# Early norms by Newton steps, a first scale for w1, sums of squares for w2 and w3

## The chip, the cores and the metric

The kernel runs on one core of a Trainium2 chip. The metric is the device time of one execution in microseconds. Its engines are PE (TensorE: matrix products, with weight loads listed apart), DVE (VectorE), ACT (ScalarE), POOL (GpSimd, which here also issues the indirect DMAs) and SP (SyncE, which issues the plain DMAs). Each runs its own list of instructions in order and waits on semaphores.

## The reference, cut to what matters

```python
h = take(W.T, x)                                   # 4 x 512 tokens, 128 features
h = h + ssm_block(layernorm(h))                    # s_t = tanh(A s_{t-1} + B x_t); y = Wo(sigmoid(Wg C s + bg) * C s) + bo
h = h + moe(layernorm(h))                          # top-1 of 8 experts, plus a shared expert
# expert:  y = w2[e] (silu(w1[e] x) * w3[e] x) ;  shared: sw2 gelu(sw1 x)
```

w1, w2 and w3 hold 8 experts of 128 x 512 values each. The recurrence runs over 512 positions.

## The kernel before, in words

All 2048 tokens stand as 16 tiles of 128 rows, in 8 pairs of tiles. The program has five stages.

**Gather and first norm.** POOL gathers each tile's embedding rows with an indirect DMA (line 341). For each pair DVE computes mean and variance (lines 740 to 746, all in the helper `statistics`), POOL raises the variance to the power -0.5 (`rstd`, line 349), DVE normalises (line 750), PE transposes both tiles into a PSUM bank (line 412, `turn_pair`), and DVE copies them to `x_in` (line 768). POOL's list interleaves the two jobs: from the fourth pair on, two gathers, then the root of the pair two before.

**The scan.** The recurrence is cut into chunks of 16 positions that run side by side, each warmed up over 40 earlier positions, so it takes 56 steps. In a step PE adds the input product (line 425) and the state product (line 427) in one bank, and ACT takes the tanh (line 627) that the next state product needs. The first 16 steps need one new tile each, so a pair of tiles serves two steps. PE's transposes of pair n+1 stand in its list behind step 2n.

**Splitting the weights, beside the scan.** The expert products use float16 weights as a high and a low half. Both need a power-of-two scale from the largest magnitude of each of six weight matrices. DVE finds the largest magnitudes as the weights land (line 754; w1, w3 and w2 in 24 parts of 128 x 512), all six in one chain: PE transposes the row maxima behind step 32 (`MAX_STEP`, line 432), DVE reduces them and makes a diagonal (lines 786 and 787), PE spreads it behind step 34 (line 435), and DVE forms the scales (lines 790 to 804). From step 38 (`HIGH_STEP`) ACT makes one eighth of a high half of w3 (line 637) or w2 (line 639) behind each tanh. DVE makes all halves of sw1, sw2, gate and w1 (lines 810 and 811), then the low halves of w3 (line 817).

**Attention, second norm, shared expert.** `gate`, `kept`, `up` and `down` on PE; gelu and the high half of the activations on ACT (lines 667 and 672); the low half on DVE (line 885, `act_low_half`). The eight low halves of w2 stand in DVE's list between eight of these. PE sorts the tokens by expert; POOL then gathers the 20 blocks of rows (line 371).

**Experts.** 20 blocks of 128 rows, software pipelined, one expert each (lines 587, 600 and 612 on PE), scatter-added to the output by POOL (line 378).

The order of instructions on each engine is written out by hand, and so are the semaphores. `then_wait` makes DVE wait for its own last instruction.

Of the kernel before, what the change touches and what calls it, by code (L numbers as in the profile page):

```python
# [32 lines left out]
P = 128  # L33
BATCH, SEQ = 4, 512
EXPERTS, INNER = 8, 512
# [17 lines left out]
MAX_STEP = 32  # L53
HIGH_STEP = MAX_STEP + 6
# [4 lines left out]
WEIGHTS = 6  # L59
BLOCKS = TILES + EXPERTS - 1  # L60
# [46 lines left out]
def build(nc, tok, consts, places, emb, sq, bg, bo, gate, w1, w3, w2, sw1, sw2, out, x_rows):  # L107
    with ExitStack() as ctx:
# [24 lines left out]
        part_max = sb("part_max", [P, 3, PARTS])  # L133
        max_rows = sb("max_rows", [P, WEIGHTS])
        max_col = sb("max_col", [WEIGHTS, 1])
        max_diag = sb("max_diag", [WEIGHTS, WEIGHTS])
# [19 lines left out]
        rstd = sb("rstd", [P, TILES])  # L156
# [66 lines left out]
        def xblk(k):  # L223
# [15 lines left out]
            sem(n) for n in ("max_ready", "max_turned", "diag_ready", "max_spread", "scales_ready"))  # L239
        w_high, sh_split, w_split = sem("w_high"), sem("sh_split"), sem("w_split")  # L240
# [94 lines left out]
        def _(pool):  # L335
            pool.wait_ge(tok_in, 16)

            for n in range(PAIRS + 2):
                if n < PAIRS:
                    for t in pair_tiles(n):  # L340
                        pool.indirect_dma_start(out=emb_rows[:, t, :], out_offset=None, in_=emb,  # L341
                                                in_offset=bass.IndirectOffsetOnAxis(ap=tok_sb[:, t:t + 1], axis=0),
                                                ).then_inc(gathered[n], 16)
                if n >= 2:
                    t0 = pair_tiles(n - 2)[0]
                    if n == 2:
                        pool.wait_ge(small_in, 80)
                    pool.wait_ge(var_ready, n - 1)
                    pool.tensor_tensor(rstd[:, t0:t0 + 2], vareps[:, t0:t0 + 2], cst[:, C_POW:C_POW + 2], ALU.pow  # L349
                                       ).then_inc(rstd_ready, 1)  # L350
# [51 lines left out]
        def _(pe):  # L402
# [16 lines left out]
            for i in range(STEPS):  # L419
# [10 lines left out]
                if i == MAX_STEP:  # L430
                    pe.wait_ge(max_ready, 1)
                    pe.transpose(bank[5][0:WEIGHTS, 0:P], max_rows[:], ident).then_inc(max_turned, 1)
                if i == MAX_STEP + 2:
                    pe.wait_ge(diag_ready, 1)
                    pe.matmul(bank[6][:, 0:WEIGHTS], ones[0:WEIGHTS, :], max_diag[:], start=True, stop=True
                              ).then_inc(max_spread, 1)
# [187 lines left out]
        def _(act):  # L624
            for i in range(STEPS):
                act.wait_ge(pre_ready, i + 1)
                act.activation(states[:, (i + 1) * COLS:(i + 2) * COLS], bank[i % 2][:, 0:COLS], ACT.Tanh  # L627
                               ).then_inc(state_ready, 1)

                j = i - HIGH_STEP  # L630
                if 0 <= j < 2 * EXPERTS:
                    if j == 0:
                        act.wait_ge(scales_ready, 1)
                    e = j % EXPERTS
                    cols = slice(e * INNER, (e + 1) * INNER)
                    if j < EXPERTS:
                        act.activation(w3_hl[:, 0, cols], w3_sb[:, cols], ACT.Copy, scale=scale[:, 1:2]).then_inc(w_high, 1)  # L637
                    else:
                        act.activation(w2_hl[:, e * IC:(e + 1) * IC, 0, :],  # L639
                                       w2_sb[:, cols].rearrange("i (c d) -> i c d", d=P), ACT.Copy, scale=scale[:, 2:3]).then_inc(w_high, 1)  # L640
# [81 lines left out]
        def _(dve):  # L722
# [33 lines left out]
            def greatest_part(j):  # L756
                dve.wait_ge(w_in[j], 16)
                return greatest(part_max[:, j // PARTS, j % PARTS:j % PARTS + 1],
                                (w1_sb, w3_sb, w2_sb)[j // PARTS][:, part(j)])

            for s in range(PAIRS + 2):
                if 0 <= s - 2:
                    n = s - 2
                    dve.wait_ge(rstd_ready, n + 1)
                    normalise(norm_rows, emb_rows, meanvar, rstd, pair_tiles(n), n, norm_ready)
                    p0 = pair_tiles(n)[0]
                    dve.wait_ge(norm_turned, n + 1)
                    dve.tensor_copy(x_at[:, p0:p0 + PPP, :, PADK:XB],
                                    bank[2 + n % 2][:, 0:PC].rearrange("h (p b c) -> h p b c", p=PPP, b=BATCH)
                                    ).then_inc(x_ready, 1)  # L770
                if s < PAIRS:
                    dve.wait_ge(gathered[s], 32)
                    statistics(emb_rows, stats, meanvar, vareps, pair_tiles(s), var_ready)
                if s == 1:
                    dve.wait_ge(wgc_done, 1)
                    dve.tensor_copy(wgc[:], bank[4][:, 0:P]).then_inc(wgc_ready, 1)
            dve.wait_ge(sh_weights_in, 32)
            greatest(max_rows[:, 3:4], sw1_sb[:])
            greatest(max_rows[:, 4:5], sw2_sb[:])
            greatest(max_rows[:, 5:6], gate_sb[:])  # L780
            for j in range(3 * PARTS):
                ins = greatest_part(j)
            then_wait(ins)
            dve.tensor_reduce(max_rows[:, 0:3], part_max[:], AX.X, ALU.max).then_inc(max_ready, 1)
            dve.wait_ge(max_turned, 1)
            then_wait(dve.tensor_reduce(max_col[:], bank[5][0:WEIGHTS, 0:P], AX.X, ALU.max))
            dve.tensor_scalar(max_diag[:], ident[0:WEIGHTS, 0:WEIGHTS], max_col[:], None, ALU.mult).then_inc(diag_ready, 1)

            dve.wait_ge(max_spread, 1)
            then_wait(dve.tensor_copy(max_all[:], bank[6][:, 0:WEIGHTS]))  # L790
            then_wait(dve.tensor_scalar(max_exp[:], max_all[:].bitcast(I32), 0x7F800000, None, ALU.bitwise_and))
            then_wait(dve.tensor_scalar(max_exp_in[:], max_exp[:], float(97 << 23), float(167 << 23), ALU.max, ALU.min))
            then_wait(dve.tensor_scalar(scale_i[:], max_exp_in[:], -1.0, float(268 << 23), ALU.mult, ALU.add))
            then_wait(dve.tensor_scalar(unscale_i[:], scale_i[:], -1.0, float(254 << 23), ALU.mult, ALU.add))

            dve.tensor_scalar(silu_in, unscale[:, 0:1], 1 / X_SCALE, None, ALU.mult)
            dve.tensor_scalar(prod_scale, scale[:, 0:1], 2.0 ** -29 / X_SCALE, None, ALU.mult)
            dve.tensor_scalar(gelu_in, unscale[:, 3:4], 1 / X_SCALE, None, ALU.mult)
            dve.tensor_scalar(act_scale, scale[:, 3:4], 2.0 ** -7, None, ALU.mult)
            dve.tensor_tensor(inv_w1w3[:], unscale[:, 0:1], unscale[:, 1:2], ALU.mult)  # L800
# [21 lines left out]
            def w3_low(j):  # L822
                cols = slice(j * INNER, (j + 1) * INNER)
                low_part(w3_hl[:, 1, cols], w3_hl[:, 0, cols], w3_sb[:, cols], 1, j)
# [6 lines left out]
            for j in range(EXPERTS - 4):  # L831
                w3_low(j)
# [225 lines left out]
```

## Time and profile before

| | us |
|---|---|
| median of 3 runs | 213.08 |
| lowest and highest | 211.31, 214.35 |
| the profiled execution's own time | 211.55 |
| its span | 209.7 |

| engine | busy us | share of the span |
|---|---|---|
| PE | 150.2 | 72% |
| DVE | 138.1 | 66% |
| ACT | 91.8 | 44% |
| POOL | 83.3 | 40% |

Times in the rows are microseconds from the start of the span; the profiled execution's own time is 1.85 us longer than its span. The share of busy time is an average over five stages with different limits, so a stage is read from its own stretch: which engine the others wait for there, and how long one of its instructions takes.

### The profile page before, as it was taken

Reading aid. Unit: us, or ns where it says so; the run is one execution under the profiler, and the core shown is the slowest. Engines: PE = TensorE matmul, PEld = TensorE weight load, DVE = VectorE, ACT = ScalarE, POOL = GpSimd, SP = SyncE. Lnnn points to the kernel's source line nnn. Section 1 sums busy time; section 2 is a strip of 40 time slices with the busy share of each in tenths; the row PEclk is TensorE's granted clock in tenths of the full one; section 3 lists DMA queues with packets and bytes.
Section 4 is the critical chain, followed back from the end, with each engine's and each line's share of the span. In section 5 each row is a group of like instructions: output and inputs, shape, how many; then the busy total and the mean of one; then the engine's idle time right before and its main releaser. Section 6 shows DMA issues by size and latency. Waiting matters only on the chain.

```text
span 209.7 us, 3175 instructions
## 1 busy us (share of the span) xinstructions
PE 150.2 (72%) x998; PEld 106.1 (51%) x998; DVE 138.1 (66%) x363; ACT 91.8 (44%) x199; POOL 83.3 (40%) x80
## 2 busy tenths in 40 slices
PE   0158899888888789587169932366999999999610
PEld 0046786566666477343046611065477776776410
DVE  0366668995998689958939831033488888887710
ACT  2002113333699357679424422031866666555300
POOL 4788839000000023300017777500036666665550
PEclk9999999999999999958856975559999999999975
DMA  5545359930000001210001132213004222223240
GB/s 164 170 138 149 91 165 305 386 129 0 2 3 0 0 3 70 81 50 3 0 2 45 48 100 63 39 11 146 7 0 38 29 25 28 25 28 31 25 41 0
DMA packets 9955, 13.83 MB, mean 66 GB/s; under 512 B 1936, under 2 KB 4752, under 8 KB 9936
## 3 DMA queue, kind: packets, MB, share of 16 engines
q1 hardware_dynamic: 5904, 9.91, 14.2%
q0 software_dynamic: 4032, 3.67, 11.5%
q8 instruction: 11, 0.18, 0.4%
q14 instruction: 8, 0.07, 0.1%
HBM read 10.17 MB, written 3.41 MB: 65 GB/s over the span
## 4 chain that ended last, share of the span: by engine, by line
PE 44%; ACT 15%; DVE 12%; POOL 11%; another core or an unknown queue 7%; issue 7%; DMA 1%; POOLq 0%; ACTq 0%
PE bank L587 12%; PE bank L427 8%; POOL emb_rows L341 7%; PE bank L612 6%; ACT states L627 5%; PE bank L530 4%; PE bank L476 4%; PE bank L600 4%; ACT bank L667 3%; ACT w_hl L637 2%; ACT states L672 2%; POOL rstd L349 2%; ACT w_hl L639 2%; PE bank L425 2%
## 5 line engine op out<-in xcount | busy, mean ns | idle before, releaser
L378 POOL DMA_INDIRECT out<-out_blk,row_of x20 | 31.1, 1557 | 36.7 <-DVE out_blk L1017 36.7
L627 ACT ACTIVATE states<-bank 128x128 f32<-128x128 f32 x56 | 15.5, 277 | 43.1 <-PE bank L427 31.2
L427 PE MATMUL bank<-states,sq_sb 128*128 128x128 f32 x112 | 29.7, 352 | 5.4
L587 PE MATMUL bank<-w_hl,xblk_t 128*128 x120 | 29.1, 380 | 1.0 <-issue 1.0
L427 PEld LDWEIGHTS bank<-states,sq_sb 128*128 128x128 f32 x112 | 19.4, 217 | 14.3 <-ACT states L627 14.2
L425 PE MATMUL bank<-x_in,sq_sb 128*128 128x128 f32 x112 | 25.4, 313 | 1.3 <-issue 0.7
L530 PE MATMUL bank<-sw_hl,states 128*128 128x128 f16 x128 | 16.9, 248 | 11.3 <-issue 11.1
L360 POOL TENSOR_TENSOR rstd<-vareps,cst 128x2 f32<-128x2 f32 x8 | 5.5, 690 | 47.4 <-DVE vareps L746 47.4
L885 DVE SCALAR_TENSOR_TENSOR w_sb<-bank,factor,states 128x512 f16<-128x512 f32 x16 | 11.8, 745 | 18.2 <-ACT states L672 11.5
L667 ACT ACTIVATE bank<-bank,factor 128x512 f32<-128x512 f32 x16 | 10.7, 674 | 27.3 <-remote 14.5
L476 PE MATMUL bank<-x_ffn,sw_hl 128*128 128x512 f16 x48 | 16.5, 467 | 7.9 <-DVE w_sb L885 7.9
L425 PEld LDWEIGHTS bank<-x_in,sq_sb 128*128 128x128 f32 x112 | 19.9, 223 | 1.8 <-issue 1.7
L530 PEld LDWEIGHTS bank<-sw_hl,states 128*128 128x128 f16 x128 | 12.3, 113 | 16.2 <-issue 14.9
L707 ACT ACTIVATE w_sb<-bank,factor 128x512 f32<-128x512 f32 x20 | 13.7, 687 | 12.7 <-PE bank L587 12.6
L991 DVE SCALAR_TENSOR_TENSOR w_sb<-bank,factor,w_sb 128x512 f32<-128x512 f32 x20 | 15.0, 751 | 5.5 <-ACT w_sb L707 3.2
L341 POOL DMA_INDIRECT emb_rows<-emb,tok_sb x16 | 15.8, 985 | 6.1 <-issue 3.9
L612 PE MATMUL bank<-w_hl,w_sb 128*128 x160 | 16.5, 246 | 2.2 <-DVE out_blk L1017 2.2
L371 POOL DMA_INDIRECT w_sb<-x_rows,row_in x16 | 15.7, 983 | 4.9 <-issue 4.9
L587 PEld LDWEIGHTS bank<-w_hl,xblk_t 128*128 128x128 f16 x120 | 11.4, 98 | 11.1 <-issue 1.4
L530 PE MATMUL bank<-sw_hl,w_sb 128*128 128x128 f16 x64 | 14.3, 250 | 1.3 <-issue 1.3
L612 PEld LDWEIGHTS bank<-w_hl,w_sb 128*128 128x128 f16 x160 | 13.0, 98 | 3.5 <-issue 2.6
L754 DVE TENSOR_REDUCE part_max<-w_sb 128x1 f32<-128x512 f32 x24 | 14.3, 675 | 0.0
(132 smaller groups left out, 270.2 us busy)
## 6 DMA issues: line engine op xcount, KB each, us to landing
w_sb<-w SPq DMA_DIRECT2D x24, 256.0 KB, 6.3
x_rows<-norm SPq DMA_DIRECT2D x4, 256.0 KB, 2.3
out<-attn_out SPq DMA_DIRECT2D x4, 256.0 KB
sw_sb<-sw SPq DMA_DIRECT2D x2, 256.0 KB
cst<-consts SPq DMA_DIRECT2D x1, 420.0 KB
sq_sb<-sq SPq DMA_DIRECT2D x1, 384.0 KB
out<-out_blk,row_of POOLq DMA_INDIRECT x20
emb_rows<-emb,tok_sb POOLq DMA_INDIRECT x16
```

What stands on the lines that cost most here:

```text
L341: pool.indirect_dma_start(out=emb_rows[:, t, :], out_offset=None, in_=emb, in_offset=bass.IndirectOffsetOnAxis(ap=tok_sb[:, t:t + 1], axis=0),
L371: pool.indirect_dma_start(out=xblk(k), out_offset=None, in_=x_rows, in_offset=bass.IndirectOffsetOnAxis(ap=row_in[:, k:k + 1], axis=0),).t ...
L378: pool.indirect_dma_start(out=out, out_offset=bass.IndirectOffsetOnAxis(ap=row_of[:, k:k + 1], axis=0), in_=out_blk[k % RING][:], in_offse ...
L425: pe.matmul(by_batch(pre), bt, x_at[:, p, :, PADK - shift:XB - shift], start=True, stop=False)
L427: pe.matmul(pre, at, states[:, i * COLS:(i + 1) * COLS], start=False, stop=True).then_inc(pre_ready, 1)
L476: mm = pe.matmul(ups[n % UPS][:], sw1_hl[:, a, i * P:(i + 1) * P], x_ffn[:, b, g * GC:(g + 1) * GC], start=(j == 0), stop=(j == 2))
L530: mm = pe.matmul(bank[2 + g % 2][:, t * P:(t + 1) * P], (act_hi, act_lo)[a][:, g, i, t * P:(t + 1) * P], sw2_hl[:, b, i * P:(i + 1) * P], ...
L587: mm = pe.matmul(hb[:], xblk_t[:, k % 3, b * P:(b + 1) * P], w[:, bass.ds(e * INNER + a * EXPERTS * INNER, INNER)], start=(j == 0), stop=( ...
L612: mm = pe.matmul(bank[6][:, 0:width], (prod_hi, prod_lo)[a][:, u, i * P:(i + 1) * P], w[:, bass.ds(at_i, width)], start=(i == 0 and a == 0 ...
L627: act.activation(states[:, (i + 1) * COLS:(i + 2) * COLS], bank[i % 2][:, 0:COLS], ACT.Tanh).then_inc(state_ready, 1)
L667: act.activation(ups[n % UPS][:], ups[n % UPS][:], ACT.Gelu, scale=gelu_in).then_inc(gelu_done, 1)
L991: dve.scalar_tensor_tensor(out=prod[:, u, :], in0=bank[2 + u][:], scalar=prod_scale, in1=silu[:, u, :], op0=ALU.mult, op1=ALU.mult).then_i ...
```

## The change

- **First norms.** POOL issues all 16 gathers before anything else. The roots of pairs 0 to 3 are computed on DVE, two pairs at a time, by a bit trick and three Newton steps (`inverse_root`); those of pairs 4 to 7 stay on POOL, behind the gathers (4 and 5 together, 6, 7). The copy of a transposed pair to `x_in` moves from DVE to ACT (`bring`), behind the tanh of an even step.
- **Scales in two groups.** The largest magnitudes of w1, sw1, sw2 and gate go through the chain of transposing and spreading first (steps 18 and 20); DVE then makes both halves of the small matrices and the high half of w1. For w3 and w2, ACT computes row sums of squares behind the tanh of steps 14 to 29 (`Square` with a running sum, `part_sum`); DVE reduces them, halves the exponent as a bound of the root, and a second chain follows (steps 31 and 33). w1's low half is cut in three pieces that stand between the steps of that chain.
- **High and low halves.** ACT's high halves of w3 and w2 start at step 35 instead of 38. All of their low halves on DVE stand ahead of attention, five of w2 ahead of the test of the chunks and three behind it.

```diff
-MAX_STEP = 32
-HIGH_STEP = MAX_STEP + 6
+EARLY = ((0, 1), (2, 3))
+LATER = ((4, 5), (6,), (7,))
+SQUARE_STEP = 14
+MAX_STEPS = (18, 31)
+HIGH_STEP = 35
...
         def _(pool):
...
+            for n in range(PAIRS):
+                for t in pair_tiles(n):
+                    pool.indirect_dma_start(out=emb_rows[:, t, :], out_offset=None, in_=emb,
...
+            for k, pairs in enumerate(LATER):
+                ts = slice(pair_tiles(pairs[0])[0], pair_tiles(pairs[-1])[1] + 1)
+                pool.wait_ge(var_ready, k + 1)
+                pool.tensor_tensor(rstd[:, ts], vareps[:, ts], cst[:, C_POW:C_POW + 2 * len(pairs)], ALU.pow
+                                   ).then_inc(rstd_ready, 1)
...
+                for b, (at_step, group) in enumerate(zip(MAX_STEPS, (FIRST, SECOND))):
+                    n = group.stop - group.start
+                    if i == at_step:
+                        pe.wait_ge(max_ready, b + 1)
+                        pe.transpose(bank[5][0:n, 0:P], max_rows[:, group], ident).then_inc(max_turned, 1)
+                    if i == at_step + 2:
+                        pe.wait_ge(diag_ready, b + 1)
+                        pe.matmul(bank[6][:, 0:n], ones[0:n, :], max_diag[b][0:n, 0:n], start=True, stop=True
+                                  ).then_inc(max_spread, 1)
...
         def _(act):
+            def bring(n):
+                p0 = pair_tiles(n)[0]
+                act.wait_ge(norm_turned, n + 1)
+                act.activation(x_at[:, p0:p0 + PPP, :, PADK:XB],
+                               bank[2 + n % 2][:, 0:PC].rearrange("h (p b c) -> h p b c", p=PPP, b=BATCH), ACT.Copy
+                               ).then_inc(x_ready, 1)
+            bring(0)
             for i in range(STEPS):
                 act.wait_ge(pre_ready, i + 1)
                 act.activation(states[:, (i + 1) * COLS:(i + 2) * COLS], bank[i % 2][:, 0:COLS], ACT.Tanh
                                ).then_inc(state_ready, 1)
+                if i % PPP == 0 and i // PPP + 1 < PAIRS:
+                    bring(i // PPP + 1)
+                j = i - SQUARE_STEP
+                if 0 <= j < 2 * PARTS:
+                    act.wait_ge(w_in[PARTS + j], 16)
+                    if j >= 1:
+                        act.wait_ge(squared, j)
+                    act.activation(attn_out[:, 0:4, :].rearrange("q t d -> q (t d)"), (w3_sb, w2_sb)[j // PARTS][:, part(j)],
+                                   ACT.Square, accum_out=part_sum[:, j // PARTS, j % PARTS:j % PARTS + 1]).then_inc(squared, 1)
                 j = i - HIGH_STEP
                 if 0 <= j < 2 * EXPERTS:
                     if j == 0:
-                        act.wait_ge(scales_ready, 1)
+                        act.wait_ge(scales_ready, 2)
...
+            def inverse_root(y, x, ts):
+                y, x, a, b = (v[:, ts] for v in (y, x, gain_a, gain_b))
+                then_wait(dve.tensor_scalar(half_bits[:, ts], x.bitcast(I32), 1, None, ALU.logical_shift_right))
+                then_wait(dve.tensor_scalar(y.bitcast(I32), half_bits[:, ts], -1.0, float(RSQRT_SEED), ALU.mult, ALU.add))
+                for _ in range(3):
+                    then_wait(dve.scalar_tensor_tensor(out=a, in0=y, scalar=-0.5, in1=x, op0=ALU.mult, op1=ALU.mult))
+                    then_wait(dve.tensor_tensor(b, a, y, ALU.mult))
+                    then_wait(dve.scalar_tensor_tensor(out=y, in0=b, scalar=1.5, in1=y, op0=ALU.add, op1=ALU.mult))
...
+            then_wait(dve.tensor_scalar(w1_hl[:, 0, :], w1_sb[:], scale_of(W1), None, ALU.mult))
+            dve.wait_ge(squared, 2 * PARTS)
+            then_wait(dve.tensor_reduce(max_rows[:, SECOND], part_sum[:], AX.X, ALU.max))
+            root = max_rows[:, SECOND].bitcast(I32)
+            then_wait(dve.tensor_scalar(sum_bits[:], root, 1, None, ALU.logical_shift_right))
+            dve.tensor_scalar(root, sum_bits[:], 1.0, float(ROOT_BIAS), ALU.mult, ALU.add).then_inc(max_ready, 1)
...
+            w1_low(slice(0, 3 * INNER))
+            turned_greatest(1, 2)
+            w1_low(slice(3 * INNER, 6 * INNER))
+            powers_of_two(1, SECOND)
...
+            w1_low(slice(6 * INNER, 8 * INNER)).then_inc(w_split, 1)
...
+            for j in range(EXPERTS):
                 w3_low(j)
+            for j in range(EXPERTS - 3):
+                w2_low(j)
...
-            for j in range(EXPERTS - 4, EXPERTS):
-                w3_low(j)
+            for j in range(EXPERTS - 3, EXPERTS):
+                w2_low(j)
...
                 act_low_half(n)
-                if n - 5 in range(EXPERTS):
-                    w2_low(n - 5)
```

The place where POOL's list begins, before and now (names: `emb_rows` the gathered rows, `rstd` the inverse roots):

```order
L341 DMA emb_rows<-emb,tok_sb 128x128 x6
L349 ISA
L349 TENSOR_TENSOR rstd<-vareps,cst 128x2
L341 DMA emb_rows<-emb,tok_sb 128x128 x2
L349 TENSOR_TENSOR rstd<-vareps,cst 128x2
L341 DMA emb_rows<-emb,tok_sb 128x128 x2
```

```order
L351 DMA emb_rows<-emb,tok_sb 128x128 x16
L358 ISA
L358 TENSOR_TENSOR rstd<-vareps,cst 128x4
L358 TENSOR_TENSOR rstd<-vareps,cst 128x2 x2
L364 TENSOR_TENSOR emb_rows<-emb_rows,bo_sb 128x512 x4
```

The roots no longer stand between gathers; the first root on POOL stands behind the sixteenth gather.

DVE's list now, from the first group's high half of w1 to the scales of w3 and w2 (names: `part_sum` the sums of squares, `w_hl` the halves; what a row waits for stands in brackets):

```order
L878 TENSOR_SCALAR w_hl<-w_sb,scale_i 128x4096
L881 TENSOR_REDUCE max_rows<-part_sum 128x2 [waits squared,dve_step]
L883 TENSOR_SCALAR sum_bits<-max_rows 128x2 [waits dve_step]
L884 TENSOR_SCALAR max_rows<-sum_bits 128x2 [waits dve_step]
L887 SCALAR_TENSOR_TENSOR w_hl<-w_sb,scale_i,w_hl 128x1536
L834 TENSOR_REDUCE max_col<-bank 2x1 [waits max_turned]
L835 TENSOR_SCALAR max_diag<-cst,max_col 2x2 [waits dve_step]
L887 SCALAR_TENSOR_TENSOR w_hl<-w_sb,scale_i,w_hl 128x1536
L840 COPY max_all<-bank 128x2 [waits max_spread]
L841 TENSOR_SCALAR max_exp<-max_all 128x2 [waits dve_step]
```

Four more small steps and three products follow before the scales are released. Two pieces of w1's low half stand inside the chain; before, the chain held none.

ACT's list now, at steps 13 to 15 and at steps 34 to 36:

```order
L647 ACTIVATE states<-bank 128x128 [waits pre_ready] x2
L657 ACTIVATE attn_out,part_sum<-w_sb 128x512 [waits w_in8]
L647 ACTIVATE states<-bank 128x128 [waits pre_ready]
L657 ACTIVATE attn_out,part_sum<-w_sb 128x512 [waits squared,w_in9]
```

```order
L647 ACTIVATE states<-bank 128x128 [waits pre_ready] x6
L667 ACTIVATE w_hl<-w_sb,scale_i 128x512 [waits scales_ready]
L647 ACTIVATE states<-bank 128x128 [waits pre_ready]
L667 ACTIVATE w_hl<-w_sb,scale_i 128x512
L647 ACTIVATE states<-bank 128x128 [waits pre_ready]
```

A tanh stands behind the first high half, and that one waits for the second group's scales.

## Rows read from the trace of the kernel before

**Rows 1.** Timeline, first norms: start us, us, engine, line, op, out<-in, xcount, idle before.

```profile
9.73 0.49 DVE L740 BATCH_NORM_STATS2 stats<-emb_rows 128x6 f32<-128x128 f32 x2 [1.93 <-DMA emb_rows<-emb,tok_sb]
10.91 0.66 DVE L750 TENSOR_SCALAR norm_rows<-emb_rows,meanvar,rstd 128x128 f32<-128x128 f32 x2
...
13.94 0.28 ACT L627 ACTIVATE states<-bank 128x128 f32<-128x128 f32 x1 [11.94 <-issue]
```

**Rows 2.** Chain of work that ended last, POOL's part: start us, us, what.

```profile
6.58 0.94 POOL emb_rows L341
...
9.08 0.94 POOL emb_rows L341
...
19.76 0.73 POOL rstd L349
...
22.97 0.73 POOL rstd L349
```

**Rows 3.** Timeline, steps of the scan on either side of 31.7 us.

```profile
28.97 0.28 ACT L627 ACTIVATE states<-bank 128x128 f32<-128x128 f32 x1 [1.71 <-PE bank L427]
...
30.13 0.28 ACT L627 ACTIVATE states<-bank 128x128 f32<-128x128 f32 x1 [0.88 <-PE bank L427]
30.31 0.64 PE L425 MATMUL bank<-x_in,sq_sb 128*128 128x128 f32 x2
...
32.28 0.39 PE L425 MATMUL bank<-x_in,sq_sb 128*128 128x128 f32 x2
...
33.98 0.28 ACT L627 ACTIVATE states<-bank 128x128 f32<-128x128 f32 x1 [0.58 <-PE bank L427]
```

**Rows 4.** Timeline, high halves on ACT behind the tanh.

```profile
54.77 0.71 ACT L637 ACTIVATE w_hl<-w_sb,scale_i 128x512 f16<-128x512 f32 x1
...
55.63 0.71 ACT L637 ACTIVATE w_hl<-w_sb,scale_i 128x512 f16<-128x512 f32 x1
```

**Rows 5.** Timeline, the chain of the scales: DVE's small steps, and the tanh beside them.

```profile
51.59 0.17 DVE L791 TENSOR_SCALAR max_exp<-max_all 128x6 int32<-128x6 int32 x1
...
51.80 0.17 DVE L792 TENSOR_SCALAR max_exp_in<-max_exp 128x6 int32<-128x6 int32 x1
...
52.03 0.28 ACT L627 ACTIVATE states<-bank 128x128 f32<-128x128 f32 x1 [0.68 <-PE bank L427]
```

**Rows 6.** Costliest groups: count | busy us, mean ns | idle. Then timeline: w1's low half.

```profile
L754 DVE TENSOR_REDUCE part_max<-w_sb 128x1 f32<-128x512 f32 x24 | 14.3, 675 | 0.0
...
58.53 4.48 DVE L811 SCALAR_TENSOR_TENSOR w_hl<-w_sb,scale_i,w_hl 128x4096 f16<-128x4096 f32 x1
```

**Rows 7.** By stretch: length, busy us (x count) of PE, PEld, DVE, ACT, POOL; PEclk, DMA.

```profile
14.00:28.00 14.00, 11.35 (x43) 9.37 (x44) 8.26 (x34) 2.43 (x9) 11.53 (x14) 1.00 0.44 126
28.00:31.70 3.70, 3.70 (x17) 3.29 (x15) 2.71 (x11) 0.83 (x3) 0.84 (x2) 1.00 0.57 169
53.00:65.00 12.00, 9.99 (x57) 7.30 (x56) 11.79 (x15) 10.84 (x27) 0.00 (x0) 1.00 0.01 2
...
86.00:89.70 3.70, 2.12 (x19) 1.12 (x18) 2.94 (x16) 2.25 (x7) 1.38 (x2) 0.97 0.19 71
89.80:93.10 3.30, 2.62 (x19) 1.30 (x18) 1.49 (x5) 2.70 (x6) 0.00 (x0) 0.50 0.21 79
...
195.30:199.00 3.70, 1.96 (x20) 1.40 (x18) 2.87 (x7) 1.19 (x2) 2.86 (x2) 1.00 0.19 18
```

**Rows 8.** Timeline, PE in the first of those two quiet stretches: its longest idle time.

```profile
87.20 0.44 PE L504 MATMUL bank<-cst,norm 128*128 128x128 f32 x2 [0.92 <-DVE x_ffn L879]
```

**Rows 9.** Timeline, shared expert: a low half of w2, gathers of blocks, the late gelu.

```profile
110.28 0.73 DVE L817 SCALAR_TENSOR_TENSOR w_hl<-w_sb,scale_i,w_hl 128x512 f16<-128x512 f32 x1
...
110.64 1.21 POOL L371 DMA_INDIRECT xblk<-x_rows,row_in  x1 [0.30 <-issue]
...
134.15 0.94 POOL L371 DMA_INDIRECT w_sb<-x_rows,row_in  x1 [0.30 <-issue]
138.14 0.66 ACT L667 ACTIVATE bank<-bank,factor 128x512 f32<-128x512 f32 x1 [9.35 <-remote]
```

More of the change, by code:

```diff
@@ L59 @@
 WEIGHTS = 6
+W1, SW1, SW2, GATE, W3, W2 = range(WEIGHTS)
+FIRST, SECOND = slice(0, 4), slice(4, 6)
+ROOT_BIAS = 127 << 22
 BLOCKS = TILES + EXPERTS - 1
@@ L754, in greatest @@
                 return dve.tensor_reduce(out_col, src, AX.X, ALU.max, apply_absolute_value=True)
-            def greatest_part(j):
-                dve.wait_ge(w_in[j], 16)
[L758 to L776, printed above, removed]
@@ new lines, in variance @@
+            def variance(pairs):
+                tiles = [t for n in pairs for t in pair_tiles(n)]
+                for n in pairs:
+                    dve.wait_ge(gathered[n], 32)
+                    for t in pair_tiles(n):
+                        ins = dve.bn_stats(stats[:, t, :], emb_rows[:, t, :])
+                then_wait(ins)
+                for t in tiles:
+                    ins = dve.bn_aggr(meanvar[:, t, :], stats[:, t, :])
+                then_wait(ins)
+                ts = slice(tiles[0], tiles[-1] + 1)
+                return dve.tensor_scalar(vareps[:, ts], meanvar[:, ts, 1], EPS, None, ALU.add), ts
@@ new lines, in normed @@
+            def normed(n):
+                if n >= 2:
+                    dve.wait_ge(norm_turned, n - 1)
+                normalise(norm_rows, emb_rows, meanvar, rstd, pair_tiles(n), n, norm_ready)
+            for pairs in EARLY:
+                ins, ts = variance(pairs)
+                then_wait(ins)
+                inverse_root(rstd, vareps, ts)
+                for n in pairs:
+                    normed(n)
+            dve.wait_ge(wgc_done, 1)
+            dve.tensor_copy(wgc[:], bank[4][:, 0:P]).then_inc(wgc_ready, 1)
@@ new lines, in scale_of, with unscale_of, split @@
+            def scale_of(c):
+                return scale[:, c:c + 1]
+            def unscale_of(c):
+                return unscale[:, c:c + 1]
+            def split(w, hl, c):
+                then_wait(dve.tensor_scalar(hl[:, 0, :], w[:], scale_of(c), None, ALU.mult))
+                return dve.scalar_tensor_tensor(out=hl[:, 1, :], in0=w[:], scalar=scale_of(c), in1=hl[:, 0, :],
+                                                op0=ALU.mult, op1=ALU.subtract)
+            dve.wait_ge(sh_weights_in, 32)
@@ new lines, in _ @@
+            greatest(max_rows[:, SW1:SW1 + 1], sw1_sb[:])
+            greatest(max_rows[:, SW2:SW2 + 1], sw2_sb[:])
+            greatest(max_rows[:, GATE:GATE + 1], gate_sb[:])
+            for j in range(PARTS):
+                dve.wait_ge(w_in[j], 16)
+                ins = greatest(part_max[:, j:j + 1], w1_sb[:, part(j)])
+            then_wait(ins)
+            dve.tensor_reduce(max_rows[:, W1:W1 + 1], part_max[:], AX.X, ALU.max).then_inc(max_ready, 1)
+            turned_greatest(0, 4)
```

112 lines of the change are left out of this document (51 added, 61 removed).

## The prediction

> **What bounds the kernel now.** I read the chain of waits first. Up to 32 us it runs through POOL and DVE: gather, root, normalise, transpose, and only then a step of the scan. From 32 us to 70 us it is the scan alone, PE and ACT taking turns, 56 steps in all. After that PE sets the pace, with gelu on ACT and the gathers of blocks as its late partners. So three things can move the end: when the scan gets its inputs, how long a step takes, and what happens in the shared expert.
>
> The first norms: POOL's root of one pair starts 3.20 us after that of the pair before it (19.76 and 22.97, [rows 2]), because two gathers of some 1.25 us each (6.58 to 9.08 in two) stand between. A pair feeds two steps, so the early scan goes at 1.6 us a step on average, while a step that waits for nothing takes 1.16 (28.97 to 30.13, [rows 3]).
>
> The clock: the page shows a granted clock of 1.00 in 14 to 28 us, but the durations say otherwise. The same input product takes 0.64 us at 30.31 and 0.39 at 32.28 [rows 3], and the free step falls from 1.16 to 0.86. I read that as the lower level, 1.2 GHz, up to about 31.7 and 2.4 GHz from there. In 14 to 28 PE was busy 11.35 of 14 us and the clock stayed low; in 28 to 31.7 it was busy throughout, and then rose [rows 7].
>
> The weight work beside the scan is off the chain: with a cast behind each tanh, casts start 0.86 us apart [rows 4], the step without one. The one place where it shows is the chain of the scales, where a tanh waited 0.68 for PE instead of 0.58 [rows 5, 3].
>
> **The change, part by part.** The sum is against the profiled execution, 211.55 us; the median of the runs, 213.08, lies 1.5 above it, within their spread. About 2% is what a measurement here can tell from no change: 208.8 to 217.3.
>
> *First norms: -2.0.* Pairs 0 and 1 share one root. Their statistics begin at 9.73 and pair 0 was normalised at 10.91 [rows 1]. In its place come four aggregations instead of two and eleven dependent small steps; such steps follow each other at 0.21 (51.59 to 51.80, [rows 5]), so 11 x 0.205 = 2.24 later, and the first tanh at 16.2 instead of 13.94. After that the inputs no longer hold the scan much: all sixteen gathers follow one another, the last is issued near 22 (6.58 is the fourth, and twelve more at 1.25 to 1.3 follow), and the root of pairs 4 and 5 stands behind it at some 22.6 to 23.4. I allow waits of 0.6 at pair 2 and 0.4 at pair 4. The copy to `x_in` moves to ACT, into the 0.88 that it waits for PE in such a step [rows 3]; a cast of twice its columns takes 0.71 [rows 4]. Steps come closer together, PE has fewer gaps, and I let the clock rise at 25 to 28 us. Step 14 then has its tanh at 31.9, where it was at 33.98. Bounds: 0, if the clock rises as late as before; -3.3, if no pair waits.
>
> *Sixteen squares on ACT: +0.8.* They stand behind the tanh of steps 14 to 29. The nearest row is the cast: same 128 x 512, 0.71 us, free [rows 4]. The square reads the same and also carries a running sum, which no row shows. A step leaves ACT 0.58 us between tanhs, and casts fit it by overlapping with the tanh ahead; anything over the cast goes into the step in full. I take 0.05 each. Bounds: 0, and 0.28 each (as if it took another tanh's time) = 4.4.
> The Trainium skill, "ScalarE: Activation LUTs", section "What ACT_TABLE_LOAD costs", gives 186 ns plus 0.833 per element with immediate operands and some 93 ns more for each pointer operand; the square has no pointer scale and the cast has one, so by that page the square is the shorter and this term is 0, and the sum 0.8 less. The cast's 0.71 agrees with it.
>
> *Scale chains: +1.7.* The first (step 18) has what it needs about 1 us early: eight maxima of 0.675 [rows 6] behind the last norm. In the second, the squares end 0.95 after tanh 29. DVE's three steps take 0.6; a piece of 1536 columns of w1's low half takes 4.48 x 1536/4096 = 1.7 [rows 6]; maximum and diagonal 0.5; then 1.7 again, then eight small steps, 1.6. The scales come out 7.1 us after tanh 29. The first cast, behind tanh 35, could start 6.05 after it. So ACT waits 1.0, tanh 36 stands behind that cast, and PE behind tanh 36; before that PE itself waits 0.7 for the diagonal at step 33, with the scan's products behind it. Bounds: 0 (the low half beside the scan is cheaper than its row) and 2.2 (both waits come after a longer square).
>
> *The clock in these waits: +6.5.* This is the largest term and the least certain. Two waits within 3 us leave PE busy for about 2 of 3.7 us. In 86 to 89.7 PE was busy 2.12 of 3.70, with no idle time longer than 0.92 [rows 8], and behind it the granted clock is 0.50 (89.8 to 93.1) [rows 7]. Against that, in 195.3 to 199 it was busy 1.96 of 3.70 and the clock stayed at 1.00 [rows 7]. If it falls, steps go at 1.16 with PE busy some 81%, as in 14 to 28, where it never rose: so I let it stay low until attention. Seventeen steps x (1.16 - 0.855) = 5.2, and one stretch of attention like that of 89.8 to 93.1, where PE was busy 2.62 us [rows 7] and at the upper level would need half, 1.3. Bounds: 0 and 8.
>
> *High and low halves.* Casts three steps sooner, in the same place: 0. The low halves on DVE, 0.73 each at most [rows 9], follow casts 0.86 apart, so the test of the chunks, behind thirteen of them, is ready near step 48 and is needed at step 53; three small products replace four at the start of attention: 0. If the casts slip by 4 us this cover is gone, and step 54 waits.
>
> *Low halves out of the shared expert: -0.4.* A gather of blocks takes 0.94 us alone and 1.21 beside a low half (110.64, 134.15) [rows 9]. Eight such low halves leave DVE. A late gelu, which waited 9.35 us for PE, comes only after the last gather (138.14); if four gathers get 0.27 shorter, it comes 1.1 sooner. But the low halves end long before it, and the activations' own low halves remain on DVE. Bounds: -1.1 and 0.
>
> Sum: -2.0 + 0.8 + 1.7 + 6.5 - 0.4 = +6.6, so 211.55 + 6.6 = **218.2**.
>
> **The rivals.**
>
> *A, the forecast:* the clock falls in the waits and stays low to the end of the scan. For it: 86 to 89.7, and 14 to 28. Against: 195.3 to 199. Its own range is 216 to 221.5, from the bounds of the other terms and 1.5 for the median. Chance 0.46.
>
> *B, the clock holds, or comes back within a few steps.* Then the waits cost their 1.7 and at most three slow steps, 0.9: 211.55 - 2.0 + 0.8 + 1.7 - 0.4 = 211.7, up to 212.6. The point that decides is whether PE's gaps of 0.7 and 1.0 count as idle enough. For it: 195.3 to 199. Range 209.5 to 215. Chance 0.38.
> [...]
>
> *C, faster:* the squares are free, the pieces of w1's low half are done in time, so the second chain makes no wait, and the norms reach their bound. 211.55 - 3.3 - 1.1 = 207.1, and 208.5 with a small wait left. It decides at the first cast: if the scales are out within 6 us of tanh 29, nothing is lost there. Against it: two pieces of 1.7 stand inside the chain whatever else happens. Chance 0.10.
>
> *D, the clock falls already in the squares.* If a square costs 0.2 or more over the step, PE's share in each falls from 83% (9.99 of 12 in 53 to 65, [rows 7]) to about two thirds, for fourteen us. Then the slow steps begin some eighteen earlier: 18 x 0.3 = 5.4 more, less the 0.8 and part of the waits that slow steps hide: 222 to 224. Chance 0.06.
>
> That the change doesn't do what it says can hardly be: the instructions stand where it puts them.
>
> **How the numbers follow.** The likeliest case gives 218.2; its own range is 216 to 221.5. Below it lies B, from 209.5. A and B together hold 0.84, and their tails reach a little beyond: 209.8 to 221.5 should hold eight in ten. Slower by over 2%, above 217.3: some 0.37 of A, all of D, and a little of B, 0.44. Faster, below 208.8: most of C, 0.09. Within: the rest, 0.47.
>
> **What would show it.** The first tanh at 16.2 and tanh 14 near 32. Tanhs 0.86 to 0.91 apart under the squares. A first cast that waits about 1 us for the scales, and a PE idle time of about 0.7 before the spreading at step 33. Behind these, tanhs 1.16 apart and input products of 0.64 us for A; 0.86 and 0.39 for B. The scan's last tanh some 5 us later in A than in B. In the shared expert, gathers of 0.94 from the first on, and the last gelu of the slow stretch 0.4 sooner in its distance from the scan's end. The forecast is wrong if the clock holds, if a square costs much over a cast, or if the shared expert, whose slow stretch ends with the last gather, changes by several us for a reason that these rows don't show.

## The result, and the profile after

The changed kernel takes 219.13 us (median of 10 executions) and the kernel before 213.07 (10); the ratio is 1.029, 95% interval 1.024 to 1.034: slower. The profiled execution took 218.30 us, its span 216.4, 6.7 more than before. Comparisons leave out disturbed executions, those over 1.5% above the fastest of their kernel; without them the median of the changed kernel is 218.52, and the experiments' times below are medians of those that are left.

Where the 6.7 us of the profiled executions lie, and what the prediction gave each part:

| stretch | before | after | difference | predicted |
|---|---|---|---|---|
| start to tanh 14 | 33.98 | 37.34 | +3.36 | -2.0 |
| tanh 14 to tanh 55 | 35.65 | 37.22 | +1.57 | +0.8 +1.7 +5.2 |
| tanh 55 to the first gather of a block | 39.68 | 39.41 | -0.27 | +1.3 |
| first gather of a block to the second block's turn on PE | 36.31 | 38.45 | +2.14 | -0.4 |
| from there to the end | 64.08 | 63.98 | -0.10 | 0 |

The sum came out where it was forecast, 6.7 against 6.6, but not from its terms, so that the two agree is luck. First, the scan's beginning. Timeline of the changed kernel (start us, us, engine, line, op, out<-in, xcount, idle before):

```profile
12.51 0.16 DVE L792 SCALAR_TENSOR_TENSOR gain_a<-rstd,vareps 128x4 f32<-128x4 f32 x1
12.70 0.16 DVE L793 TENSOR_TENSOR gain_b<-gain_a,rstd 128x4 f32<-128x4 f32 x1
...
16.62 0.28 ACT L647 ACTIVATE states<-bank 128x128 f32<-128x128 f32 x1 [1.37 <-issue]
...
17.23 0.64 PE L436 MATMUL bank<-states,sq_sb 128*128 128x128 f32 x2
...
18.46 0.16 DVE L794 SCALAR_TENSOR_TENSOR rstd<-gain_b,rstd 128x4 f32<-128x4 f32 x1 [0.56 <-DVE gain_b L793]
...
19.16 0.16 DVE L792 SCALAR_TENSOR_TENSOR gain_a<-rstd,vareps 128x4 f32<-128x4 f32 x1 [0.54 <-DVE rstd L794]
...
19.88 0.28 ACT L647 ACTIVATE states<-bank 128x128 f32<-128x128 f32 x1 [2.44 <-remote]
...
21.77 0.94 POOL L351 DMA_INDIRECT emb_rows<-emb,tok_sb  x1 [0.30 <-issue]
...
25.53 0.28 ACT L647 ACTIVATE states<-bank 128x128 f32<-128x128 f32 x1 [5.38 <-remote]
```

Tanh 0 came at 16.62 (16.2 had been predicted), and the first root's steps are 0.2 us apart. Then, from about 17.7 on, nothing that follows something else is on time. DVE's next steps, the same instructions, are 0.7 apart. Tanh 1 starts 2.0 us after the end of the product it needs, and tanh 2 at 25.53, where it had been 17.37. Only POOL's gathers go on at 1.25, to the last at 21.77; after them all is quick again. I call this a hold-up.

The same picture stands in the shared expert. Busy time by stretch, changed kernel (length; busy us and count of PE, PEld, DVE, ACT, POOL; PEclk, DMA, GB/s), then the same stage of the kernel before:

```profile
17.70:25.50 7.80, 1.38 (x5) 0.79 (x4) 2.02 (x11) 0.28 (x1) 3.80 (x5) 1.00 0.52 147
...
123.20:142.20 19.00, 4.69 (x17) 1.57 (x16) 2.16 (x3) 1.81 (x3) 11.85 (x13) 0.56 0.28 62
```

```profile
17.70:25.50 7.80, 6.58 (x26) 5.64 (x27) 4.55 (x20) 1.11 (x4) 6.49 (x8) 1.00 0.38 106
120.40:138.10 17.70, 5.32 (x27) 2.02 (x26) 2.53 (x4) 2.53 (x4) 11.32 (x12) 0.59 0.27 63
```

Little but POOL is busy in the three slow rows. The kernel before has no hold-up in its first norms, where roots stand between the gathers [rows 2], but has one in the shared expert; its late gelu [rows 9] I had taken to be waiting for PE, though the row names no engine (`remote`). Timeline of that stage, changed kernel:

```profile
113.97 1.03 POOL L380 DMA_INDIRECT xblk<-x_rows,row_in  x1 [19.64 <-DVE row_of L1032]
...
122.79 0.95 POOL L380 DMA_INDIRECT w_sb<-x_rows,row_in  x1 [0.30 <-issue]
...
126.03 0.26 PE L541 MATMUL bank<-sw_hl,states 128*128 128x128 f16 x1 [1.81 <-issue]
...
126.76 0.27 PE L541 MATMUL bank<-sw_hl,states 128*128 128x128 f16 x1 [0.35 <-issue]
...
133.85 0.66 ACT L697 ACTIVATE bank<-bank,factor 128x512 f32<-128x512 f32 x1 [10.12 <-remote]
...
137.76 0.95 POOL L380 DMA_INDIRECT w_sb<-x_rows,row_in  x1 [0.30 <-issue]
...
142.34 0.66 ACT L697 ACTIVATE bank<-bank,factor 128x512 f32<-128x512 f32 x1 [7.22 <-remote]
```

It begins near the eighth gather and ends 3.5 us after the last was issued (138.7); gelus come 10.12 and 7.22 late.

Last, the scan between. ACT's timeline, changed kernel, and PE's row at step 33:

```profile
45.14 0.28 ACT L647 ACTIVATE states<-bank 128x128 f32<-128x128 f32 x1
45.31 0.62 ACT L657 ACTIVATE attn_out<-w_sb 128x512 f32<-128x512 f32 x1
45.83 0.19 ACT L657 ACTIVATION_READ_ACCUMULATOR attn_out<-w_sb 128x1 f32 x1
45.99 0.28 ACT L647 ACTIVATE states<-bank 128x128 f32<-128x128 f32 x1
...
55.10 0.28 ACT L647 ACTIVATE states<-bank 128x128 f32<-128x128 f32 x1 [1.14 <-PE bank L436]
55.95 0.28 ACT L647 ACTIVATE states<-bank 128x128 f32<-128x128 f32 x1 [0.58 <-PE bank L436]
57.20 0.72 ACT L667 ACTIVATE w_hl<-w_sb,scale_i 128x512 f16<-128x512 f32 x1 [0.97 <-DVE factor L896]
57.83 0.26 ACT L647 ACTIVATE states<-bank 128x128 f32<-128x128 f32 x1
58.66 0.28 ACT L647 ACTIVATE states<-bank 128x128 f32<-128x128 f32 x1
```

```profile
54.04 0.38 PE L446 MATMUL bank<-max_diag,cst 2*128 2x2 f32 x2 [0.39 <-DVE max_diag L835]
```

A step with a square takes 0.85, as without one: the square is 0.62 and a short read of the sum, 0.19, follows. PE waits 0.39 for the diagonal behind step 33, so the next tanh has 0.56 more idle time than its neighbours (1.14 and 0.58), and the first cast waits 0.97. Behind them steps go on at 0.83 to 0.86: here the clock did not fall.

### The profile page after: what moved, and what is told of

The parts are those of the page before. It is cut to its first block, busy times and chain, and to the rows that moved or that the text cites. A ratio compares the mean times of both kernels' runs of the same rounds, so it can differ in the third digit from the quotient of the medians.

```text
span 216.4 us, 3243 instructions
## 1 busy us (share of the span) xinstructions
PE 147.5 (68%) x1001; PEld 103.3 (48%) x1001; DVE 130.6 (60%) x370; ACT 104.0 (48%) x239; POOL 78.6 (36%) x75
## 4 chain that ended last, share of the span: by engine, by line
PE 44%; DVE 18%; ACT 16%; issue 13%; POOL 3%; DMA 1%; another core or an unknown queue 1%; DVEq 0%; ACTq 0%
PE bank L598 12%; PE bank L541 7%; PE bank L623 6%; ACT attn_out L657 5%; PE bank L487 4%; PE bank L611 4%; PE bank L436 4%; ACT states L647 3%; PE bank L434 2%; ACT w_hl L667 2%; ACT w_hl L669 2%; ACT bank L697 2%; DVE w_hl L887 2%; POOL emb_rows L351 1%; DVE stats L770 1%
## 5 line engine op out<-in xcount | busy, mean ns | idle before, releaser
L436 PE MATMUL bank<-states,sq_sb 128*128 128x128 f32 x112 | 28.3, 337 | 8.1 <-issue 1.9
L436 PEld LDWEIGHTS bank<-states,sq_sb 128*128 128x128 f32 x112 | 18.1, 203 | 17.3 <-ACT states L647 14.5
L434 PE MATMUL bank<-x_in,sq_sb 128*128 128x128 f32 x112 | 24.2, 300 | 1.2 <-issue 1.2
L487 PE MATMUL bank<-x_ffn,sw_hl 128*128 128x512 f16 x48 | 18.1, 496 | 8.8 <-DVE w_sb L972 6.7
L541 PE MATMUL bank<-sw_hl,states 128*128 128x128 f16 x128 | 15.5, 245 | 10.1 <-issue 10.1
L434 PEld LDWEIGHTS bank<-x_in,sq_sb 128*128 128x128 f32 x112 | 18.5, 208 | 1.9 <-issue 1.7
L351 POOL DMA_INDIRECT emb_rows<-emb,tok_sb x16 | 15.3, 959 | 7.0 <-issue 4.6
L380 POOL DMA_INDIRECT w_sb<-x_rows,row_in x16 | 15.1, 943 | 4.9 <-issue 4.9
L541 PE MATMUL bank<-sw_hl,w_sb 128*128 128x128 f16 x64 | 13.8, 247 | 2.2 <-issue 2.2
L1089 DVE TENSOR_TENSOR w_sb<-bank,w_sb 128x512 f16<-128x512 f32 x20 | 13.6, 682 | 0.5 <-ACT w_sb L744 0.5
```

Source lines behind the costliest of these rows:

```text
L380: pool.indirect_dma_start(out=xblk(k), out_offset=None, in_=x_rows, in_offset=bass.IndirectOffsetOnAxis(ap=row_in[:, k:k + 1], axis=0),).t ...
L434: pe.matmul(by_batch(pre), bt, x_at[:, p, :, PADK - shift:XB - shift], start=True, stop=False)
L436: pe.matmul(pre, at, states[:, i * COLS:(i + 1) * COLS], start=False, stop=True).then_inc(pre_ready, 1)
L487: mm = pe.matmul(ups[n % UPS][:], sw1_hl[:, a, i * P:(i + 1) * P], x_ffn[:, b, g * GC:(g + 1) * GC], start=(j == 0), stop=(j == 2))
L541: mm = pe.matmul(bank[2 + g % 2][:, t * P:(t + 1) * P], (act_hi, act_lo)[a][:, g, i, t * P:(t + 1) * P], sw2_hl[:, b, i * P:(i + 1) * P], ...
```

## The experiments

Each edits the changed kernel or the kernel before; 8 and 11 make several edits at once. The cuts show the lines that matter, and `...` stands for what is left out. `pace` is a tile that nothing reads; `ones` and `powers` stand for two columns of constants each.

**1. Space the early gathers.**

```diff
+                if 2 <= n < PAIRS - 1:
+                    pool.tensor_tensor(pace[:, 2 * n:2 * n + 2], ones, powers, ALU.pow)
```

> The changed kernel with one more root (0.72 us, of constants, into a tile that nobody reads) in POOL's list behind the third to the seventh pair of gathers, so that these go at about 1.6 us each, as before the change, and no longer at 1.25. Theory 1, gathers back to back: more than about ten of them at 1.25 us hold up the completions of all engines until they have drained. Then the second chain of small steps on DVE goes at 0.2 us a step to its end, tanh 2 (at 25.53 in the changed kernel) comes by 20, tanh 14 at 33 to 34.5 instead of 37.34, and the time is 215 to 216.5. Theory 2, the chain of dependent steps on DVE is slow by itself beside POOL's gathers: the steps stay 0.7 apart, tanh 2 near 25, and the time 219 or more.

Timeline:

```profile
17.55 0.17 DVE L798 SCALAR_TENSOR_TENSOR rstd<-gain_b,rstd 128x4 f32<-128x4 f32 x1
...
17.75 0.16 DVE L796 SCALAR_TENSOR_TENSOR gain_a<-rstd,vareps 128x4 f32<-128x4 f32 x1
...
18.56 0.28 ACT L651 ACTIVATE states<-bank 128x128 f32<-128x128 f32 x1 [0.88 <-issue]
...
28.61 0.39 ACT L644 ACTIVATE x_in<-bank 128x256 f32<-128x256 f32 x1 [3.79 <-PE bank L425]
...
59.19 0.28 ACT L651 ACTIVATE states<-bank 128x128 f32<-128x128 f32 x1 [0.24 <-PE bank L440]
60.35 0.28 ACT L651 ACTIVATE states<-bank 128x128 f32<-128x128 f32 x1 [0.27 <-PE bank L440]
```

The hold-up is gone: steps 0.2 apart, tanh 2 at 18.56. Theory 2 falls. But the time is not the expected 215 to 216.5: 217.65 (two executions, 217.00 and 218.29), which can't be told from the 218.52 of the changed kernel. Tanh 14 came at 35.89, only 1.5 sooner and not at 33 to 34.5, because the root of pairs 4 and 5 stands behind the sixteenth gather, now issued at 25.36, and the scan waited 3.79 for that pair. And in the profiled execution the clock fell after the waits of the second chain: tanhs 1.16 apart at 59 us, PEclk 0.66 in 57 to 61.5, then back, for 0.9.

**2. The same gathers without the weight loads.**

```diff
-                if 1 + j < PAIRS:
-                    sp.wait_ge(gathered[1 + j], 32)
+                if j == 0:
+                    sp.wait_ge(gathered[PAIRS - 1], 32)
```

> The changed kernel with the loads of w1, w3 and w2 held until the last gather has landed; the scan's inputs don't depend on them. Only the first 30 us matter (later work waits for the weights, some 2 to 8 us). Theory 1, the gathers alone: small steps 0.7 apart and tanh 2 near 25, as with the loads. Theory 3, gathers and weight loads together fill the DMA engines or the ways into SBUF: without the loads the steps are 0.2 apart and tanh 2 comes by 20.

Timeline:

```profile
17.98 0.16 DVE L792 SCALAR_TENSOR_TENSOR gain_a<-rstd,vareps 128x4 f32<-128x4 f32 x1 [0.54 <-DVE rstd L794]
...
18.69 0.16 DVE L793 TENSOR_TENSOR gain_b<-gain_a,rstd 128x4 f32<-128x4 f32 x1 [0.54 <-DVE gain_a L792]
...
25.03 0.28 ACT L647 ACTIVATE states<-bank 128x128 f32<-128x128 f32 x1 [6.77 <-remote]
```

The hold-up is still there, with the DMA engines at a share of 0.17 in 16 to 25 us, where it is 0.59 with the loads. Theory 3 falls: the gathers alone do it. (217.24 us, one execution.)

**3 and 4. Space the gathers of blocks,** in the kernel before and in the changed one.

```diff
             for k in range(FEW):
                 take_block(k)
+                if k >= 3:
+                    pool.tensor_tensor(pace[:, 2 * k + 20:2 * k + 22], ones, powers, ALU.pow)
```

> The kernel before, with one root of constants on POOL behind the fourth and each later gather of blocks, so that these go at about 2 us each instead of 1.25. Theory 1: the stretch from 120.4 to 138.1 in which PE issues one product each 0.7 us is the same hold-up by gathers back to back; it is gone, the last gelu comes 8 to 12 us sooner, and the time is 202 to 207. Rival, the slow stretch comes from the low clock or from the shared expert's own chain of waits: it stays, gathers end 15 us later, and the time is 213 or more.

> The same spacing of the gathers of blocks in the changed kernel, the early gathers left back to back. Theory 1: no slow stretch in the shared expert (123.2 to 142.2 in the changed kernel), 208 to 212 instead of 219.1, while the hold-up in the first norms stays. Rival: 219 or more.

The kernel before: 199.10 (two executions), ratio 0.937 (0.931 to 0.943). The changed kernel: 199.44 (one execution; all four lie between 199.44 and 204.74), where it had been 218.52. Both are below the expected 202 to 207 and 208 to 212. Stretch of the kernel before with spaced gathers, and rows of its POOL and PE:

```profile
112.00:132.00 20.00, 17.87 (x209) 13.69 (x208) 14.90 (x24) 10.92 (x18) 17.77 (x19) 0.92 0.29 90
```

```profile
148.76 1.64 POOL L379 DMA_INDIRECT out<-out_blk,row_of  x1 [0.19 <-issue]
...
152.88 1.46 PE L615 MATMUL bank<-w_hl,w_sb 128*128 x8 [3.60 <-DVE out_blk L1020]
```

PE is busy 17.87 of 20 us. So the slow stretch was not PE's own work, nor the clock's doing: the low clock there (0.59 above) follows from a PE that is held up, since it is 0.92 here. From the first gather to the second block's turn the kernel before takes 19.33 us instead of 36.31, the changed kernel 19.99 instead of 38.45. The first add of an output stands behind the last gather, at 148.76; 9.6 us after the second block's turn, as in the kernel before (145.62 and 155.23), would have been 139.5. PE waits 3.60 for an output buffer at 152.88.

In the profiled execution of the changed kernel (204.17 us) the clock fell behind the second chain's waits, and tanhs went at 1.16 for eight steps. Two of its stretches:

```profile
57.00:61.50 4.50, 3.44 (x13) 2.74 (x13) 4.05 (x6) 3.72 (x9) 0.00 (x0) 0.64 0.00 0
61.50:66.00 4.50, 4.50 (x16) 3.60 (x16) 2.85 (x5) 3.39 (x9) 0.00 (x0) 0.50 0.00 0
```

**5. Undo the first norms.** All of that part as before, the rest as changed.

```diff
-            for pairs in EARLY:
-                ins, ts = variance(pairs)
-                then_wait(ins)
-                inverse_root(rstd, vareps, ts)
...
+            for s in range(PAIRS + 2):
+                if 0 <= s - 2:
+                    n = s - 2
+                    dve.wait_ge(rstd_ready, n + 1)
...
```

> The changed kernel with the first norms as before the change: two gathers, then a root on POOL, in turn; no Newton steps; the copy to x_in on DVE. All else as changed. This is the term of the first norms by itself, put at -2.0 in the prediction. If gathers back to back hold up the engines (theory 1), tanh 14 returns from 37.34 to 34.0 and the time falls by 3.3, to 215.5 to 216.5. If the prediction's own sum for this part were right and something else made the early scan late, undoing it would make the time 2 us longer, 221.

Both expectations failed: 222.63, ratio 1.051 (1.038 to 1.064). Tanh 14 did return, to 34.35, 3.0 sooner. But the maxima of w1 end about when they do in the changed kernel (39.62 and 39.30), and the scan, now earlier, is at step 18 before them. The last step of the maxima in the changed kernel and here, PE's row, and the stretches that follow:

```profile
39.14 0.16 DVE L866 TENSOR_REDUCE max_rows<-part_max 128x1 f32<-128x8 f32 x1
```

```profile
39.46 0.16 DVE L828 TENSOR_REDUCE max_rows<-part_max 128x1 f32<-128x8 f32 x1
39.68 0.32 PE L445 MATMUL bank<-cst,max_rows 128*4 128x128 f32 x1 [1.94 <-DVE max_rows L828]
```

```profile
37.00:40.90 3.90, 1.82 (x10) 1.52 (x9) 3.08 (x8) 1.68 (x7) 0.00 (x0) 0.86 1.05 397
41.00:50.00 9.00, 9.00 (x33) 7.14 (x31) 6.33 (x18) 6.57 (x23) 0.00 (x0) 0.50 0.21 74
...
60.00:74.00 14.00, 13.97 (x49) 11.16 (x50) 9.84 (x14) 10.88 (x25) 0.00 (x0) 0.51 0.01 1
```

After an idle time of 1.94 the clock is at 0.50, 1.2 GHz, from 41 to 50 us with steps 1.16 apart, and again, behind the second chain's waits, from 60 to 74. That is the mechanism of case A, at about its predicted size (18 steps of 0.3, where 17 were forecast), though in another kernel than the one it was predicted for, in two stretches, and not up to the end of the scan.

**6. Low halves of w2 back in the shared expert.**

```diff
                 act_low_half(n)
+                if n - 5 in range(EXPERTS):
+                    w2_low(n - 5)
```

> The changed kernel with the eight low halves of w2 back between the activations' low halves in the shared expert. The prediction's term: gathers of blocks get slower by some 0.27 us each, +0.4. Theory 1: slower gathers hold up PE later and for a shorter time, so the slow stretch shrinks by 1 to 2 us and the time falls to 217 to 218; the first experts product comes 36.3 us after the first gather, as before the change, and not 38.4.

216.64 (three executions), ratio 1.023 (1.008 to 1.037), which by itself can't be told from the changed kernel's 1.029 (1.024 to 1.034). The stretch can: from the first gather (113.80) to the second block's turn (150.53) 36.73 us, where the kernel before has 36.31, and the changed kernel and the profiles of 1, 2, 5 and 7 have 37.99 to 39.04. From the first to the last gather it is 24.74 us instead of 23.79. So with the work on DVE back, the gathers are slower and the stretch is shorter.

**7. The second chain one step later.**

```diff
-MAX_STEPS = (18, 31)
-HIGH_STEP = 35
+MAX_STEPS = (18, 32)
+HIGH_STEP = 36
```

> The changed kernel with the second chain of scales one step later on PE (steps 32 and 34) and the first cast at step 36 instead of 35. By the prediction's term for the chains PE's wait for the diagonal (0.56) and ACT's wait for the scales (0.97) both vanish: 1.6 less, 217.5. If the waits only move to the next step behind, the time stays at 219. Without these idle times the clock has no cause to fall between 57 and 70 us, so the executions should also lie closer together.

216.94 (216.38 to 217.15), ratio 1.026 (1.015 to 1.036), not to be told from the changed kernel's 1.029. ACT's row of the first cast:

```profile
57.04 0.72 ACT L667 ACTIVATE w_hl<-w_sb,scale_i 128x512 f16<-128x512 f32 x1 [0.58 <-DVE factor L896]
```

PE's wait is gone, ACT still waits 0.58; tanh 14 to 55 takes 36.36 instead of 37.22, half of what was expected. The four executions lie within 0.8 us.

**8. All roots on DVE, both kinds of gathers spaced, the chain of 7.**

```diff
-EARLY = ((0, 1), (2, 3))
-LATER = ((4, 5), (6,), (7,))
+EARLY = ((0, 1), (2, 3), (4, 5), (6,), (7,))
+LATER = ()
...
```

> The changed kernel with all that the runs so far point to: roots of all pairs by Newton steps on DVE (in groups 0-1, 2-3, 4-5, 6, 7) and none on POOL, a root of constants behind the third to the sixth pair of early gathers and behind each gather of blocks from the fourth on, and the two steps of no_waits. From after_blocks_paced (203.4): tanh 14 at 32 to 33.5 instead of 37 or more, 4 to 5 less; waits 1.6 less: 197 to 198.5, below the kernel before with spaced gathers (200.65). If the Newton steps of the last pairs come too late on DVE, tanh 14 is near 35 and the time 200.

203.41, ratio 0.961 (0.949 to 0.973): not better than the kernel before with spaced gathers (0.937), and above both times that were expected. Tanh 14 came at 35.84, where 1, with the later roots on POOL, has 35.89 and the kernel before 33.98. DVE is busy without a pause from 22.30 to 34, with eleven dependent steps for each of the last three groups, and the scan waits for pairs 4 and 7. ACT's rows:

```profile
26.82 0.39 ACT L646 ACTIVATE x_in<-bank 128x256 f32<-128x256 f32 x1 [2.66 <-PE bank L427]
...
34.54 0.39 ACT L646 ACTIVATE x_in<-bank 128x256 f32<-128x256 f32 x1 [1.87 <-PE bank L427]
```

**9 and 10. Cheaper spacings for the kernel before:** behind every second gather only, and twelve such gathers ahead with the other eight each behind an add.

```diff
             for k in range(FEW):
                 take_block(k)
+                if k >= 3 and k % 2 == 1:
+                    pool.tensor_tensor(pace[:, 2 * k + 20:2 * k + 22], ones, powers, ALU.pow)
```

```diff
-            for k in range(FEW):
+            for k in range(12):
...
             for k in range(sure):
                 add_block(k)
+                if 12 + k < FEW:
+                    take_block(12 + k)
```

> The kernel before, with a root of constants behind every second gather of blocks from the fourth on (eight of them, not sixteen): some 1.6 us a gather, as in the early gathers of the kernel before, which hold nothing up. In before_blocks_paced the gathers keep POOL until 148.8, the adds of the output start late, and PE waits 3.6 us for an output buffer at 152.9. If 1.6 us a gather is slow enough, there is no slow stretch and no such wait: 196. If hold-ups begin at some rate between 1.25 and 2 us, part of the slow stretch is back and the time is 203 to 208.

> The kernel before, with twelve gathers of blocks ahead (a root of constants behind every second one from the fourth) and the other eight each behind one add of an output block in the experts' stage, where they are needed 2.5 us apart. Theory 1: no slow stretch, the adds start on time: 195 to 197. If an add with a gather behind it holds up the engines, or an expert waits for its block, the experts' stage is longer than its 64 us of before and the time is 200 or more.

197.05, ratio 0.929 (0.924 to 0.935), and 198.00, ratio 0.933 (0.927 to 0.939). The first, by stretch:

```profile
110.00:130.00 20.00, 17.06 (x203) 13.27 (x203) 15.42 (x25) 9.79 (x17) 16.82 (x18) 0.90 0.27 84
```

1.6 us a gather holds nothing up, and PE's wait for an output buffer is down to 0.28. No other kernel here has a lower time. The second lies 1 us above the upper end of its expectation; why is open.

**11. What the rest of the change is worth.** The changed kernel with the norms of before, chains at 22 and 33, casts from 38, and spacing as in 9.

```diff
-MAX_STEPS = (18, 31)
-HIGH_STEP = 35
+MAX_STEPS = (22, 33)
+HIGH_STEP = 38
...
```

> What the change is worth where nothing is held up: the changed kernel with the first norms of the kernel before (two gathers and a root in turn), the chains at steps 22 and 33 and the first cast at 38, so that neither waits, and a root of constants behind every second gather of blocks. Beside blocks_paced_half (197.05), which is the kernel before with the same spacing, it differs by the squares on ACT, the two groups of scales and the low halves ahead of attention. If those cost nothing in the scan and spare DVE eight low halves in the shared expert: 195.5 to 197. If the waits of the chains are still there: 198 to 200.

197.50, ratio 0.933 (0.928 to 0.937), beside 0.929 (0.924 to 0.935) for 9: nothing that can be told apart. From the first gather of a block to the second block's turn it takes 20.08 us, and 9 takes 19.96, so moving the low halves costs nothing where the gathers are spaced. The chains are not quite free of waits: PE still waits 0.31 for the second diagonal.

## Why the prediction was right, and where it was not

The direction and the number were right (218.2 against 219.13); the reason given for the number was not, and that it came out is luck.

- **First norms, -2.0: the step that failed most, by 5.4.** Its arithmetic to tanh 0 held (16.2 and 16.62). What failed is "after that the inputs no longer hold the scan much: all sixteen gathers follow one another". Sixteen gathers back to back hold up every engine from about the twelfth on; 1 and 2 show that their spacing decides and the weight loads don't. Tanh 2 came at 25.53, and at 18.56 where the gathers are spaced; part of these 7 us the scan had made up by tanh 14 (37.34, where 31.9 was forecast). Whether 31.9 could be reached stays open, because no run issues the gathers back to back without the hold-up. The slow stretch of the shared expert in the kernel before showed the same: the prediction read its late gelu as waiting for PE, and didn't ask what PE was waiting for.
- **Squares, +0.8: 0.** The lower bound held. By the figures of the Trainium skill, "ScalarE: Activation LUTs", section "What ACT_TABLE_LOAD costs", it would have been 0 too, and the square's 0.62 agrees with them.
- **Scale chains, +1.7: +1.57,** in the two places named (0.56 behind step 33, with the 0.7 predicted, and 0.97 at the first cast, with 1.0). 7 gives half of it back. That the first chain has what it needs in time held too (39.30, and PE takes it up at 40.56), but only with a scan that the hold-up had made late: with tanh 14 at 34.35, PE waited 1.94 for it (5).
- **Clock, +6.5: 0 in the profiled execution.** What rival B, given 0.38, says of the clock is what happened there. But the mechanism is real. Six profiles have the same waits in the second chain (0.97 at the cast): behind them the clock held in three, the changed kernel, 2 and 6, and fell in three, for three steps in 1, eight in 4 and eleven in 5. In 5 it fell behind the first chain's wait of 1.94 as well, 23 us altogether. What decides between them stays open.
- **Low halves, -0.4: +1.9** (-0.27 + 2.14; the first is not shown to be theirs). The sign was wrong, for the same reason as the first norms: gathers that go faster hold up more (6), and with spaced gathers nothing of it is left (11).

So two terms that were missed, +5.4 and +2.3, stand where the clock's +6.5 and the squares' +0.8 were put. No rival named the hold-up. Without it, B's 211.7 might have been near, but no run shows the whole change as it stands without a hold-up. 11 shows the change without its first norms and with later chains: where nothing is held up, that part neither costs nor gives.

What the engines are held up by is not settled. The traces show that starts which follow another instruction come 0.5 us and more late on PE, DVE and ACT alike, while POOL issues on. They also show that records are missing there: from 10 to 26 us the changed kernel's trace keeps 33 landings of transfers at semaphores and that of 1 keeps 140, though the DMA engines moved no less (146 and 127 GB/s). The Trainium skill, "NOTIFIC — the notification-queue block", section "7.1 Overflow: three behaviours, one of which stalls the engine", says that the block which writes the engines' records for a profiler can be set so that a full queue stalls the engine that makes them, until software has drained it. No run here shows whether that is what happens. Each of these executions left records, so whether the hold-up is there without a profiler is open too, and with it what spacing is worth there.

## What to carry to other kernels

In these profiled executions a row of indirect gathers cost other engines time without any wait for them in the program: look for a stretch in which PE, DVE and ACT are all idle with "issue" or "remote" as the reason while POOL issues on, and try spacing the gathers before speeding up anything else. Work that seems to be in the way of such gathers may be what spaces them, so moving it off can make the kernel slower. A sum that comes out right proves no term of it; compare stretch by stretch.

## What the hardware showed that I had not expected

- Gathers of 128 rows issued 1.25 us apart hold up PE, DVE and ACT from about the eighth (blocks) or twelfth (embeddings) on, to about 3 us after the last; issued 1.6 us apart on average they don't. Spacing those of blocks took 15 us, 7%, off the kernel before (212.12 to 197.05).
- A running sum on a square adds a read of 0.19 us to it, which fits into the time ACT has between two tanhs.
- After PE had been idle for 1.94 us its clock stood at 0.50, 1.2 GHz, from 41 to 50 us, though PE was busy all that time (5).
